# Attention stacks on TensorE: each head's scores and values contracted over 64 rows in two row tiles and two PSUM banks, without zero blocks

**Profiler page.** One profiled execution on the slowest core, in us unless ns is written; L12 is line 12 of the kernel. 1 busy time (PEld: TensorE's weight loads), 2 busy tenths in 40 slices (PEclk: granted clock), 3 DMA queues, 4 the chain that ended last, 5 costly groups with the idle time before them and its releaser, 6 DMA issues.

```text
span 4852.3 us, 113599 instructions
## 1 busy us (share of the span) xinstructions
PE 4412.9 (91%) x39821; PEld 2761.9 (57%) x39821; DVE 3615.8 (75%) x6251; ACT 2672.8 (55%) x5643; POOL 2946.4 (61%) x1633
## 2 busy tenths in 40 slices
PE   7998989989989899887799899898998998998998
PEld 4655646646656566455466466565664665655554
DVE  7868868868778688566688687786886877865554
ACT  4645646646456466355466465564664655634564
POOL 6858849768588498000298586784985867830000
PEclk9999999999999999898899999999999999999999
DMA  2111111111111111000011111111111111100000
GB/s 64 34 36 36 30 41 31 44 28 33 38 33 34 38 35 44 5 0 0 9 34 46 27 32 40 32 32 39 34 46 28 31 40 32 33 16 1 0 0 9
DMA packets 118963, 141.50 MB, mean 29 GB/s; under 512 B 43772, under 2 KB 66296, under 8 KB 116984
## 3 DMA queue, kind: packets, MB, share of 16 engines
q1 hardware_dynamic: 118648, 137.42, 11.3%
HBM read 35.60 MB, written 1.05 MB: 8 GB/s over the span
## 4 chain that ended last, share of the span: by engine, by line
DVE 38%; PE 31%; issue 21%; ACT 4%; POOL 3%; DVEq 2%; ACTq 1%; POOLq 0%; DMA 0%; SPq 0%
DVE ss L992 8%; DVE t L989 8%; DVE t L987 6%; DVE mx L1039 5%; PE OB L496 4%; PE TB L449 4%; DVE pr L1042 3%; PE SB L572 3%; PE OB L686 3%; PE QB L580 3%; PE OB L572 3%; ACT sq L784 2%; PE OB L513 2%; DVE sm L1017 2%; DVE osb L1024 1%
## 5 line engine op out<-in xcount | busy, mean ns | idle before, releaser
L441 PE MATMUL QB<-wqkv,xst 128*128 128x512 f32 x2304 | 1187.5, 638 | 66.6 <-DVE t L989 43.4
L336 POOL TENSOR_TENSOR t<-t 128x512 f32<-128x512 f32 x768 | 970.9, 1273 | 424.0 <-DVE t L989 416.4
L339 POOL TENSOR_TENSOR rn<-rn,mhalf 128x16 f32<-128x16 f32 x384 | 1115.2, 2904 | 42.8 <-DVE rn L999 16.0
L987 DVE TENSOR_TENSOR t<-QB,rot 128x512 f32<-128x512 f32 x768 | 525.3, 684 | 329.0 <-ACT sq L784 295.8
L345 POOL TENSOR_TENSOR t<-t,rn 128x1024 f32<-128x1024 f32 x384 | 730.7, 1903 | 62.2 <-POOL rn L339 62.2
L441 PEld LDWEIGHTS QB<-wqkv,xst 128*128 128x128 f32 x2304 | 378.8, 195 | 533.7 <-ACT xs L828 217.3
L329 POOL TENSOR_TENSOR rstd<-ve,mhalf 128x8 f32<-128x8 f32 x36 | 61.4, 1704 | 973.2 <-DVE ve L948 973.0
L813 ACT ACTIVATE kT<-TB 64x512 f32<-64x512 f32 x768 | 454.1, 591 | 234.2 <-PE TB L449 220.2
L989 DVE TENSOR_TENSOR t<-QB,rot 128x512 f32<-128x512 f32 x768 | 522.8, 681 | 0.0
L992 DVE TENSOR_REDUCE ss<-sq 128x8 f32<-128x512 f32 x768 | 519.1, 676 | 0.0
L784 ACT ACTIVATE sq<-QB 128x512 f32<-128x512 f32 x768 | 438.3, 593 | 128.9 <-PE QB L441 103.0
(11 more groups left out here) (178 smaller groups left out, 6608.0 us busy)
## 6 DMA issues: line engine op xcount, KB each, us to landing
vj<-xs SPq DMA_DIRECT2D x1536, 64.0 KB, 2.0
wqkv<-L_ffn_Wqkv SPq DMA_DIRECT2D x12, 1536.0 KB, 6.7
wo<-L_ffn_Wo SPq DMA_DIRECT2D x12, 512.0 KB, 4.1
w<-L_ffn_W SPq DMA_DIRECT2D x12, 341.0 KB
w<-L_ffn_W SPq DMA_DIRECT2D x12, 128.0 KB
xs<-L_attn_x SPq DMA_DIRECT2D x8, 128.0 KB, 3.2
tabs<-rotary SPq DMA_DIRECT2D x1, 1024.0 KB, 6.1
out<-xs SPq DMA_DIRECT2D x8, 128.0 KB, 2.5
```

Source lines behind the costliest of these rows:

```text
L336: gp.tensor_tensor(t1[:, g, c, :], t1[:, g, c, :], t2[:, c % 2, :], ALU.add).then_inc(S["add_done"], 1)
L339: gp.tensor_tensor(rn[:, g, 1, 16 * k:16 * k + 16], rn[:, g, 0, 16 * k:16 * k + 16], mhalf[:, 0:1].to_broadcast([P, 16]), ALU.pow).then_in ...
L441: pe.matmul(QB[c % 2][:, :], xst[:, g, :], wqkv[:, BATCH * c:BATCH * c + BATCH], start=True, stop=True).then_inc(S["qkv_done"], 1)
L987: dve.tensor_tensor(t1[:, g, c4, :].rearrange("p (h d) -> p h d", d=DH), QB[c4 % 2][:, :].rearrange("p (h d) -> p h d", d=DH), cos.to_broa ...
```

**Old kernel.**

| what | value |
|---|---|
| measured time, median of 3 | 4861.87 us (4851.26 to 4862.75) |
| profiled execution's span | 4852.3 us |
| TensorE matmul busy | 4412.9 us, 91% of the span |
| TensorE weight load busy | 2761.9 us, 57% |
| VectorE busy | 3615.8 us, 75% |
| GpSimd busy | 2946.4 us, 61% |
| ScalarE busy | 2672.8 us, 55% |
| score matmuls, L474, x12288 | 378.5 us busy |
| value matmuls, L496, x12288 | 412.6 us busy |

**Computes.**

```python
def local_attention(q, k, v):            # b=8, h=16, n=256, d=64
    w = 32; nw = n // w
    ...                                  # bk2, bv2: the window and the one before it, 64 keys
    sim = jnp.einsum('bhwie,bhwje->bhwij', bq, bk2) * 8.0
    sim = jnp.where(mask, -jnp.finfo(sim.dtype).max, sim)
    attn = jax.nn.softmax(sim, -1)
    out = jnp.einsum('bhwij,bhwje->bhwie', attn, bv2)
...
def attn_layer(x, Wqkv, qs, ksc, Wo):
    q, k, v = split(x @ Wqkv)            # 128 -> 3 x 1024
    q, k = l2norm(q) * qs, l2norm(k) * ksc
    ...                                  # rotary tables on q and k
    return local_attention(q, k, v) @ Wo # 1024 -> 128
...
for i in range(6):
    x = attn_layer(shift_tokens(x), ...) + x
    x = ffn_layer(shift_tokens(x), ...) + x
```

**Patch.** The key buffer becomes one tensor without the head axis, `[P, 2, PAIRS, QUADS, 2, WIN]`, and each value buffer loses its head axis. A head's scores contract over its own 64 partitions: `h2` = 0 on partitions 0 to 63, `h2` = 1 on 64 to 127, 32 stationary and 64 moving columns each, and the two heads of a pair write two PSUM banks. The values go the same way. So the source's matmuls are twice as many, each with half the rows and half the moving columns. ScalarE copies the keys out of PSUM in two copies of 128 partitions for a tile, where it used four of 64 partitions. A bank now holds one head of every pair, so maxima, subtraction, exponential, sums and division use other strides over the same element counts. Both halves of the scores are signalled after the last matmul, the transposes of probabilities wait for both exponentials, the values run as one block ahead of the transposes of k (they were two halves around it), and the mask matmuls move from early in `attend` to just before the scores. One matmul with one column over the whole array is put ahead of the values. Cleared buffers are smaller, and a clear between the stacks is gone.

```diff
 
-        kT = [sb(f"kT{g}", [P, PAIRS, QUADS, 2, 2, WIN]) for g in range(2)]
+        kT = sb("kT", [P, 2, PAIRS, QUADS, 2, WIN])
         mx = sb("mx", [P, 2, HEADS])
...
 
-        vj = [sb(f"vj{g}", [P, QUADS, 2, BATCH]) for g in range(2)]
+        vj = [sb(f"vj{g}", [P, QUADS, BATCH]) for g in range(2)]
         osb = sb("osb", [P, PAIRS, 2, DH])
...
         iraw = tabs[:, :, :, :].rearrange("p a w d -> p (a w d)")[:, 0:3 * HID].rearrange("p (m n) -> p m n", m=3).bitcast(i32)
-        wi = vj[0][:, :, :, :].rearrange("p j a n -> p (j a n)")[:, 0:3 * HID].rearrange("p (m n) -> p m n", m=3)
+        wi = vj[0][:, :, :].rearrange("p j n -> p (j n)")[:, 0:3 * HID].rearrange("p (m n) -> p m n", m=3)
         vec = sb("vec", [P, 8])
...
 
-        qz = kT[0][:, :, :, :, :, :].rearrange("p m j a s k -> p (m j a s k)").rearrange("p (r a k) -> p r a k", r=4, a=4)
+        qz = kT[:, :, :, :, :, :].rearrange("p g m j s k -> p (g m j s k)").rearrange("p (r a k) -> p r a k", r=4, a=4)
         kp = t1f[:, 6:8, :].rearrange("p c (r k) -> p (c r) k", k=TOKENS)
...
                             for h2 in range(2):
-                                sp.dma_start(vj[g][64 * h2 + 32 * w_par:64 * h2 + 32 * w_par + 32, j, h2, :],
+                                sp.dma_start(vj[g][64 * h2 + 32 * w_par:64 * h2 + 32 * w_par + 32, j, :],
                                              vs[32 * j:32 * j + 32, g, h2, :]).then_inc(S[f"vj_ld{g}"], 16)
...
                 for k in range(2):
-                    pe.wait_ge(S["sub_done"], G * 2 - 1 + k)
+                    pe.wait_ge(S["qkt_ev"], G * 6 + 6)
+                    pe.wait_ge(S["sub_done"], G * 2)
                     pe.matmul(SB[k][:, :].rearrange("p (m k) -> p m k", k=DH), ident_bf[:, :],
...
             def scores(G, g):
-                pe.wait_ge(S["qkt_ev"], G * 6 + 6)
                 for m in range(PAIRS):
                     for j in range(QUADS):
-                        last = pe.matmul(SB[m // 4][32 * j:32 * j + 32, P * (m % 4):P * (m % 4) + P],
-                                         qT[:, m, 32 * j:32 * j + 32],
-                                         kT[g][:, m, j, :, :, :].rearrange("p a s k -> p (a s k)"),
-                                         start=False, stop=True, skip_group_check=True)
-                    if m % 4 == 3:
-                        last.then_inc(S["sc_done"], 1)
+                        for h2 in range(2):
+                            r = slice(64 * h2, 64 * h2 + 64)
+                            last = pe.matmul(SB[h2][32 * j:32 * j + 32, DH * m:DH * m + DH],
+                                             qT[r, m, 32 * j:32 * j + 32],
+                                             kT[r, g, m, j, :, :].rearrange("p s k -> p (s k)"),
+                                             start=False, stop=True, skip_group_check=True)
+                last.then_inc(S["sc_done"], 2)
 
...
                 def free(k):
-                    pe.wait_ge(S["exp_done"], G * 2 + k + 1)
+                    pe.wait_ge(S["exp_done"], G * 2 + 2)
                     pe.wait_ge(S["ot_ev"], G * 2 - 1 + k)
...
 
-            def values(G, g, v_no, y_no, k):
-
-                if k == 0:
-                    pe.wait_ge(S["y_add"], y_no)
-                    pe.wait_ge(S[f"vj_ld{g}"], v_no * 128)
-                    pe.wait_ge(S["pt_ev"], G * 2 + 2)
-                pe.wait_ge(S["on_done"], G * 2 - 1 + k)
-                for m in range(4 * k, 4 * k + 4):
+            def values(G, g, v_no, y_no):
+
+                pe.wait_ge(S["y_add"], y_no)
+                pe.wait_ge(S[f"vj_ld{g}"], v_no * 128)
+                pe.wait_ge(S["pt_ev"], G * 2 + 2)
+                pe.wait_ge(S["on_done"], G * 2)
+                pe.matmul(OB[1][:, 0:1], ident_bf[:, :], mask_bf[:, 0, 0:1], start=True, stop=True, skip_group_check=True)
+                for m in range(PAIRS):
                     for j in range(QUADS):
-                        last = pe.matmul(OB[m // 4][32 * j:32 * j + 32, P * (m % 4):P * (m % 4) + P],
-                                         pT[:, m, 32 * j:32 * j + 32], vj[g][:, j, :, DH * m:DH * m + DH],
-                                         start=True, stop=True, skip_group_check=True)
-                    if m % 4 == 3:
-                        last.then_inc(S["pv_done"], 1)
+                        for h2 in range(2):
+                            r = slice(64 * h2, 64 * h2 + 64)
+                            last = pe.matmul(OB[h2][32 * j:32 * j + 32, DH * m:DH * m + DH],
+                                             pT[r, m, 32 * j:32 * j + 32], vj[g][r, j, DH * m:DH * m + DH],
+                                             start=True, stop=True, skip_group_check=True)
+                last.then_inc(S["pv_done"], 2)
 
...
                 def free(k):
-                    pe.wait_ge(S["on_done"], G * 2 + k + 1)
+                    pe.wait_ge(S["on_done"], G * 2 + 2)
                     if b:
...
                     p_transposes(G - 2, g)
-                if b:
-                    masks(G - 1, 0 if n < 3 else (1 if (n - 1) // 2 % 2 else 2))
                 if a and g == 0:
...
                 if c:
-                    values(G - 2, g, W + (n - 2) // 2 + 2, W + (n - 2) // 2 + 1, 0)
+                    values(G - 2, g, W + (n - 2) // 2 + 2, W + (n - 2) // 2 + 1)
                 if b:
                     k_transposes(G - 1, 1 - g)
-                if c:
-                    values(G - 2, g, W + (n - 2) // 2 + 2, W + (n - 2) // 2 + 1, 1)
                 if beside:
...
                 if b:
+                    masks(G - 1, 0 if n < 3 else (1 if (n - 1) // 2 % 2 else 2))
                     scores(G - 1, 1 - g)
...
                         act.wait_ge(S["qkt_done"], (G - 1) * 4 + k + 3)
-                        for h2 in range(2):
-                            r = slice(64 * h2, 64 * h2 + 64)
-                            act.activation(kT[1 - g][r, 4 * k:4 * k + 4, :, h2, slot, :],
-                                           TB[k][r, :].rearrange("p (m j q) -> p m j q", m=4, q=WIN), ACT.Copy).then_inc(S["qkt_ev"], 1)
+                        act.activation(kT[:, 1 - g, 4 * k:4 * k + 4, :, slot, :],
+                                       TB[k][:, :].rearrange("p (m j q) -> p m j q", m=4, q=WIN), ACT.Copy).then_inc(S["qkt_ev"], 2)
                 if a:
...
                         act.wait_ge(S["sub_done"], (G - 1) * 2 + k + 1)
-                        t = pr[:, 1 - g, 4 * k:4 * k + 4, :, :].rearrange("p m a k -> p (m a k)")
+                        t = pr[:, 1 - g, :, k, :]
                         act.activation(t, t, ACT.Exp, scale=QK_SCALE).then_inc(S["exp_done"], 1)
...
             for g in range(2):
-                dve.memset(kT[g][:, :, :, :, :, :], 0.0)
-                dve.memset(vj[g][:, :, :, :], 0.0)
+                dve.memset(kT[:, g, :, :, :, :], 0.0)
+                dve.memset(vj[g][:, :, :], 0.0)
             dve.memset(Y[:, :, 0, :], 0.0).then_inc(S["cst_done"], 1)
...
                     dve.wait_ge(S["exp_done"], Gc * 2 + 2)
-                    dve.tensor_reduce(sm[:, g, :], pr[:, g, :, :, :].rearrange("p m a k -> p (m a) k"), AX.X, ALU.add).then_inc(S["sum_done"], 1)
+                    dve.tensor_reduce(sm[:, g, :].rearrange("p (a m) -> p a m", a=2), pr[:, g, :, :, :].rearrange("p m a k -> p a m k"), AX.X, ALU.add).then_inc(S["sum_done"], 1)
                     dve.wait_ge(S["sum_done"], Gc + 1)
...
                         dve.wait_ge(S["pv_done"], Gc * 2 + k + 1)
-                        dve.tensor_tensor(osb[:, 4 * k:4 * k + 4, :, :].rearrange("p m a d -> p (m a) d"),
+                        dve.tensor_tensor(osb[:, :, k, :],
                                           OB[k][:, :].rearrange("p (h d) -> p h d", d=DH),
...
                         dve.wait_ge(S["mx_done"], Gb * 2 + k + 1)
-                        dve.tensor_tensor(pr[:, gb, 4 * k:4 * k + 4, :, :].rearrange("p m a k -> p (m a) k"),
+                        dve.tensor_tensor(pr[:, gb, :, k, :],
                                           SB[k][:, :].rearrange("p (h k) -> p h k", k=DH),
...
             def stack(p, N0, xb):
-                if p:
-
-                    dve.wait_ge(S["as_done"], (SEQS + 1) * ROWS)
-                    dve.memset(qz[:, :, :, :], 0.0)
                 norm(N0, lambda b: batch(b, X), x_ready(xb), lambda b: batch(b, Y), "y_ready")
```

**Outcome.** The kernel now needs 1.6% more time.

The kernel took 4936.18 us (median of 4 runs, 4927.31 to 4946.59) where the kernel before, timed beside it, took 4860.67 us: ratio 1.0164, 95% interval 1.0146 to 1.0182. By the medians it is slower by 76 us. The profiled execution's span is 4944.8 us.

A forecast was written before the change was run, and what follows sets the result against it. TensorE was taken as the bound, GpSimd close behind: 1.4 us a tile saved, some 0.4 us given back, GpSimd allowing at most 1.0, so 0.45 us over 192 tiles, 4862 to 4775 us, in a range of 4680 to 4960 us.

The forecast's parts named there:

- let GpSimd cut the rest: In the stacks, GpSimd, busy 179.7 of 200 us, would limit next, so at most 1.0 us a tile could be won.
- TensorE bounds the kernel: In the stacks, TensorE was taken as the limit, busy 191.1 of 200 us, with GpSimd at 179.7 and VectorE at 172.3.
- 0.45 us a tile: Gain taken between TensorE's saving and GpSimd's limit, less in a layer's first tiles; 192 tiles give 87 us.
- the row tiles themselves: Scores and values: streaming halves from 4.1 to about 2.1 us a tile, plus 0.6 us for issuing, saving 1.4 us.
- The strongest way to slower: Weight loads for scores and values go one after another, about 29 ns each: 3.3 us more a tile, about 5500 us.
- The new waits: Values in one block and later signals give back some 0.4 us where TensorE waits for the exponentials and VectorE.

**Why the prediction was wrong.**

The prediction named TensorE as the bound, took 1.4 us a tile off it, gave 0.4 us back for new waits, let GpSimd cut the rest, and came to 4775 us where 4861.87 had been measured. The kernel took 4936 us, 1.64% more than the kernel before. Two steps failed: the sum had no term for the supply of instructions, which cost 86 us, and none for the ends of the layers, which took 56 us more even where the first cost was largely gone, as much as the tiles then won.

**The main cause, which no term of the sum held: the supply of instructions.** The change doubles the small matmuls and their weight loads. An iteration of TensorE's inner loop, four tiles, grows from 1459 such records to 2489. The shorter one stays loaded: no instruction packet in an iteration of 65.6 us. The longer one is fetched anew, 12 packets of 16 KB in each 67.2 us, and TensorE stands for 1.55, 2.34 and 1.61 us in it, waiting for nothing that the profile shows. With the loop cut from four tiles to two and not a matmul changed, no packet came in two iterations, four tiles took 64.0 us, and the kernel 4850.45 us, a ratio of 0.999 (0.9977 to 1.0003) in place of 1.0164: 86 us less. Part of the cost may come by way of TensorE's granted clock: from the fourth to the fourteenth tile of the layers it was at its lower level, 1.2 GHz, for 48 us in the changed kernel and at no time before or with the short loop; what that part is worth isn't separated. The same cut in the kernel before changed nothing (ratio 1.0008).

**What makes a fetch cost is, as far as the runs tell, the pace.** Written out without a loop, the kernel before fetched all its instructions and took 4852.57 us, as with the loop; the changed kernel, written out, took 4885 us, with 150 us of waits in scores and values. Row-tiled pairs use up 256 instructions in 1.48 us, full-height ones in 3.9. The changed kernel also fetches more (10 packets in four tiles, not 6), and the two weren't separated. The Trainium skill, "Runtime: NRT & Kernel Launch", section "Instruction fetch mechanics", gives TensorE room for 2048 instructions, 128 KiB, refilled in blocks of 256, 16 KiB; the traces agree, since 1459 records stay, 2489 don't, and the packets have 16 KB. The Trainium skill also says there that fetching is hidden because engines dispatch slower than it fills; with pairs at under 12 ns the trace shows otherwise, and the measurement decides. By the same section of the Trainium skill a taken branch to code that isn't loaded stalls, and the 2.34 us at the loop's start agree: written out, the waits before the qkv matmuls fell from 55.0 to 17.6 us.

**"TensorE bounds the kernel": in a layer VectorE's chain was ahead of it.** The step went by busy shares, 191.1 of 200 us. The chain of waits of the kernel before in the same 200 us, by line, has four lines of VectorE with 48% and TensorE's largest with 6.4%:

```profile
by line: issue 19.5%; DVE ss L992 15.0%; DVE t L989 13.8%; DVE t L987 11.1%; DVE mx L1039 8.3%; PE OB L496 6.4%; DVE pr L1042 4.6%; ACT sq L784 3.5%; DVE sm L1017 3.5%; PE TB L449 3.1%; DVE osb L1024 2.6%; DVE rn L999 1.6%; DVE Y L1005 1.3%
```

VectorE's instructions have a fixed order; in each tile it waits for the exponentials and squares of ScalarE, and for the values. From VectorE's timeline in the changed kernel with the short loop, the turn from one tile's probabilities to the next tile's rotation:

```profile
1111.76 1.27 DVE L1041 TENSOR_TENSOR pr<-SB,mx 128x512 f32<-128x512 f32 x2
1114.60 0.69 DVE L986 TENSOR_TENSOR t<-QB,rot 128x512 f32<-128x512 f32 x1 [1.56 <-ACT sq L783]
```

In four tiles of this kernel VectorE works 56.6 us, waits 5.3 us in this turn and 1.1 us for the values; that makes 63.0 us of the 64.0. In four tiles of the kernel before it worked 56.4 us and waited 5.6 and 2.5 us, of 65.6. So the wait in the turn hardly moved, and the wait for the values gave 1.4 of the 1.6 us won. The groups of these two rows, first of the kernel before, then of the one with the short loop:

```profile
L987 DVE TENSOR_TENSOR t<-QB,rot 128x512 f32<-128x512 f32 x768 | 525.3, 684 | 329.0 <-ACT sq L784 295.8 <-POOL t L336 28.7 <-issue 4.5
L1024 DVE TENSOR_TENSOR osb<-OB,rs 128x512 f32<-128x512 f32 x384 | 256.6, 689 | 149.2 <-PE OB L496 135.8
```

```profile
L986 DVE TENSOR_TENSOR t<-QB,rot 128x512 f32<-128x512 f32 x768 | 524.5, 683 | 331.0 <-ACT sq L783 291.1 <-POOL t L336 31.2 <-issue 8.6
L1023 DVE TENSOR_TENSOR osb<-OB,rs 128x512 f32<-128x512 f32 x384 | 247.4, 686 | 100.0 <-PE OB L499 92.4
```

Of the 4.3 us that TensorE's busy time fell in four tiles (62.92 to 58.64), 1.6 us came off the time and the rest became idle time of TensorE: its waits before the transposes of outputs and of probabilities rose from 9.4 and 26.7 us to 115.2 and 84.2 us over the whole kernel. When, in that kernel, the values were put in two halves around the transposes of k and the mask matmuls back to their early place, VectorE's wait for the values rose to 203.1 us and the kernel took 4947 us.

**The gain inside a layer was nearly the one forecast.** The sum had 0.45 us a tile; with the short loop four tiles take 64.0 us for 65.6, so 0.40 us a tile. That the figure came out is in part luck, as it had been put between a gain of TensorE and a bound of GpSimd, and what held it down was VectorE. In the first three tiles of the layers nothing was won (533.6 us before, 533.7 with the short loop), and the tiles gave 55 us in all, where the sum had 87.

**The ends of the layers, which the sum left at nothing.** Once GpSimd has taken the last reciprocal roots of a layer, the layer has only its last scores, values and projections to do, and GpSimd is busy 6.4 of the next 26 us. With the short loop the twelve stretches from there to the end of the last output projection take 382.5 us for 326.6: 56 us more, as much as the tiles win. In one such end at full clock the stretch took 27.75 us for 25.90; in most of the others TensorE's granted clock fell to 1.2 GHz and they took up to 34 us. In one of 33.30 us, TensorE had worked 16.3 of the 20 us before the clock fell, and then the sixteen records of the last projection took 6.31 us, for 3.72 at full clock. The clock was at that level for 123 us of these ends, 34 us before the change. As an estimate from these figures, 34 of the 56 us come in the ends with a lower clock, and 22 are there without it. How much of either is owed to the joint signals and how much to the waits of 1.0 to 2.4 us for nothing visible, one of which is left near each of the twelve ends, and why the clock falls in one end and not in another, stays open.

**Right, or nearly: the row tiles themselves.** The sum had 2.7 us a tile for scores and values in place of 4.1; they take 1.48 us each, 2.96 with the one-column matmul aside. So the saving is 1.1 us, not 1.4. The strongest way to slower that was named, weight loads one after another at 29 ns and about 5500 us, is ruled out: 128 loads and their matmuls fit in 1.48 us.

**The new waits had the right size in the sum, in the wrong place.** The values in one block and the later signals were to give back 0.4 us a tile, which is 77 us; the new order put alone into the kernel before cost 90 us (ratio 1.0188, 1.0171 to 1.0205). That they are near is luck: 32 us of it lie between the first and the last tile of the layers, 0.17 us a tile, and 52 us in the layers' ends. Part of it is a wait for the long key copies, which the change removes, so how much of it is left in the changed kernel isn't settled. What is settled is the net: with the short loop, row tiles, shorter key copies and the new order together come to nothing (0.9977 to 1.0003), where the sum had 87 us of gain (192 x 0.45 is 86).

**What to carry to other kernels.**

Splitting matmuls into smaller tiles of the array multiplies instructions. Count those of the innermost loop, loads too, before and after, and look at the instruction packets of one iteration: where they rise from none to some, try a shorter body. To see what a faster engine is worth, go by the chain of waits and by the idle time of the engine that leads it, not by busy shares; 191 of 200 us busy did not make TensorE the bound here. And look at the stretches where a layer begins and ends by themselves: a gain of 55 us in the tiles was lost there, with the granted clock beside it.

Signals that come only at the end of a block move the whole block: with two banks written by every pair of heads, the values in one piece ahead of the transposes of k did better than in two halves around them (4850 us for 4947, with the mask matmuls moved too).

**What the runs showed of the hardware that I had not expected.**

TensorE can outrun its instructions. Row-tiled pairs of load and matmul go out at under 12 ns, and scores stopped after 115 of 128 records for 1.55 us in an iteration that fetches 12 blocks of 16 KB; the kernel before fetches 6 blocks in four tiles when its loop is written out, and shows no wait. A loop of 1459 records stays loaded from one iteration to the next, with no packet in 65.6 us; one of 2489 doesn't, with 12 in 67.2 us.

TensorE's granted clock can take back what a shorter stretch of TensorE gives: at the layers' ends it was at 1.2 GHz for 123 us with the short loop and for 34 us before, and sixteen records of matmuls with 256 columns took 6.31 us where the clock was at that level and 3.72 at the upper one.
